# Row turns ahead of weight turns, and the low halves placed elsewhere, in the attention of an audio tower's second layer

## The diff under test

It alters the order of instructions on three engines and one wait; all the arithmetic stays. On TensorE the turns of rows k + 1 and k + 2 come ahead of the turn of the weights, and the weights' turn waits until the low halves of all rows turned so far are made. ScalarE's copies follow that order. On VectorE the low halves of rows k, k + 1, k + 2 come one behind each of the rotations 2, 3 and 4, and the low half of the output of chunk c - 1 is made at the end of chunk c, no longer behind the first two rotations of chunk c + 1.

```diff
--- before.py
+++ after.py
@@ -829,12 +829,12 @@
                     high(k)
                     normed(k + 2)
                 moved(c, 5)
-                if c:
-                    weights_turned(c - 1)
                 if inner:
                     high(k + 1)
                     high(k + 2)
-                if c == 0:
+                if c:
+                    weights_turned(c - 1)
+                else:
                     normed(k)
                     normed(k + 1)
                     high(k)
@@ -1250,9 +1250,9 @@
                                                Fm["kr"][d, s * SL:(s + 1) * SL], start=False, stop=s == 15)
                 ins.then_inc(f_sc, 1)
 
-            def turn(c, k):
+            def turn(c):
                 pe.wait_ge(f_s, c + 1)
-                pe.wait_ge(ln_lo, ready(2 * NT + k))
+                pe.wait_ge(ln_lo, ready(2 * NT + min(NT, GT * (c + 3)) - 1))
                 for w in range(4):
                     pe.wait_ge(f_pe, free(4 * c + w))
                     for g in range(G4):
@@ -1294,12 +1294,11 @@
                     project(c, j)
                     if inner and j == 4:
                         row_turn_l1(k)
+                if inner:
+                    row_turn_l1(k + 1)
+                    row_turn_l1(k + 2)
                 if c:
-                    turn(c - 1, k if inner else NT - 1)
-                if inner:
-                    for j in (k + 1, k + 2):
-                        pe.wait_ge(f_pe, ready(4 * (c - 1) + 2 + j % 2))
-                        row_turn_l1(j)
+                    turn(c - 1)
                 scores(c)
                 if c == 0:
                     for j in range(GT):
@@ -1309,7 +1308,7 @@
                     project(c + 1, 1)
                 if c:
                     weighted(c - 1)
-            turn(CH - 1, NT - 1)
+            turn(CH - 1)
             weighted(CH - 1)
 
             pe.wait_ge(wa_lo, UNITS + 1)
@@ -1902,8 +1901,6 @@
                 k = GT * (c + 1)
                 rotate(c, 0)
                 rotate(c, 1)
-                if c > 1:
-                    y_low(c - 2)
                 if c:
                     if c + 1 < CH:
                         group_stats(c + 1)
@@ -1911,12 +1908,9 @@
                     weights(c - 1)
                 for j in range(2, 5):
                     rotate(c, j)
-                    if j == 2 and 0 < c < CH - 1:
-                        low(k)
+                    if 0 < c < CH - 1:
+                        low(k + j - 2)
                 rotated(c)
-                if 0 < c < CH - 1:
-                    low(k + 1)
-                    low(k + 2)
                 if c == 0:
                     returned(GT + 2)
                     total_stats(GT + 2)
@@ -1925,7 +1919,7 @@
                     centred(c, range(k, k + GT))
                 else:
                     centred(c)
-            y_low(CH - 2)
+                    y_low(c - 1)
             dve.wait_ge(wa_hi, UNITS + 1)
             split_lo(wo[1][:].rearrange("p a b -> p (a b)"), wo_st, wo[0][:].rearrange("p a b -> p (a b)"), wa_lo)
             weights(CH - 1)
```

## The computation

```python
h = h + _L1_attn_ref(_layernorm(h, axis=-1), L1_attn_Wq, L1_attn_Wk, L1_attn_Wv, L1_attn_Wo)
...
N_HEAD, N_KV_HEAD, k = 16, 4, 32
Q = Q * cos + rotate_half(Q) * sin
K = K * cos + rotate_half(K) * sin
scores = jnp.einsum('bhqk,bhsk->bhqs', Q, K) / jnp.sqrt(jnp.float32(k))
scores = jnp.where(causal[None, None], scores, -jnp.inf)
A = jax.nn.softmax(scores, axis=-1)
Y = jnp.einsum('bhqs,bhsk->bhqk', A, V)
Y = Y.transpose(0, 2, 1, 3).reshape(B, T, D)
return Y @ Wo
```

## Where the time went without the edit

| | |
|---|---|
| median of 3 runs | 1490.66 us |
| time of the profiled execution | 1490.66 us |
| its span | 1488.9 us |
| PE busy | 1294.1 us (87%) |
| DVE (VectorE) busy | 916.9 us (62%) |
| ACT (ScalarE) busy | 629.9 us (42%) |
| POOL (GpSimd) busy | 259.4 us (17%) |
| mean granted TensorE clock, share of full speed | 0.933 |
| 1200 to 1230 us: PE, DVE, ACT busy | 25.84, 20.89, 11.22 us |
| 1230 to 1267 us: PE, DVE, ACT busy | 33.13, 26.23, 11.91 us |

### Profiler output for the unedited kernel

One profiled execution on the slowest core, in us unless ns is written; L12 is line 12 of the kernel. 1 busy time (PEld: TensorE's weight loads), 2 busy tenths in 40 slices (PEclk: granted clock), 3 DMA queues, 4 the chain that ended last, 5 costly groups with the idle time before them and its releaser, 6 DMA issues.

```text
span 1488.9 us, 30422 instructions
## 1 busy us (share of the span) xinstructions
PE 1294.1 (87%) x10676; PEld 825.1 (55%) x10690; DVE 916.9 (62%) x1918; ACT 629.9 (42%) x1066; POOL 259.4 (17%) x304
## 2 busy tenths in 40 slices
PE   6878899999999999995857999999994888668997
PEld 3436677777777777773524544444442556324443
DVE  5776365556566555658782545555335777688886
ACT  3444444344444434441513444444532333236664
POOL 2444000000000000000002333233335640010000
PEclk9997999999999999997688999999997898789999
DMA  5121343434344343521404776776434640000000
GB/s 184 59 76 43 101 171 136 180 136 184 116 152 170 135 180 136 184 85 43 173 1 154 260 276 235 275 259 228 135 114 124 94 66 3 2 0 8 22 21 32
DMA packets 42703, 184.26 MB, mean 124 GB/s; under 512 B 8688, under 2 KB 9200, under 8 KB 34832
## 3 DMA queue, kind: packets, MB, share of 16 engines
q0 software_dynamic: 19744, 95.41, 19.4%
q1 hardware_dynamic: 19440, 75.41, 14.4%
q10 hardware_dynamic: 3456, 12.58, 2.4%
HBM read 135.65 MB, written 47.73 MB: 123 GB/s over the span
## 4 chain that ended last, share of the span: by engine, by line
PE 56%; DVE 21%; issue 14%; ACT 4%; POOL 2%; DMA 2%; DVEq 1%; ACTq 0%; another core or an unknown queue 0%; POOLq 0%; SPq 0%
PE ps L919 14%; PE ps L921 14%; PE ps L920 14%; PE ps L1026 3%; PE ps L1009 3%; DVE ff L1997 2%; DVE amf L2004 1%; POOL rt_out L472 1%; PE ps L1042 1%; PE ps L1110 1%; PE ps L1343 1%; PE ps L1361 1%; PE ps L1127 1%; DVE nrm L1726 1%; DVE bst L1460 1%
## 5 line engine op out<-in xcount | busy, mean ns | idle before, releaser
L919 PE MATMUL ps<-nT_hi,wa_hi 128*128 128x368 f16 x448 | 148.3, 331 | 11.9 <-DVE wa_lo L1390 8.1
L920 PE MATMUL ps<-nT_lo,wa_hi 128*128 128x368 f16 x448 | 147.9, 330 | 0.0
L921 PE MATMUL ps<-nT_hi,wa_lo 128*128 128x368 f16 x448 | 147.6, 330 | 0.0
L1554 DVE TENSOR_TENSOR a<-sq,E 92x368 f32<-92x368 f32 x64 | 31.7, 535 | 136.3 <-ACT sq L690 136.3
L1726 DVE SCALAR_TENSOR_TENSOR nrm<-ps,xg,nrm 128x256 f32<-128x256 f32 x61 | 29.5, 484 | 133.1 <-ACT nrm L733 110.7
L502 POOL DMA_INDIRECT xg<-xrow,idx x61 | 61.1, 1002 | 276.2 <-PE ps L1110 108.9
L919 PE MATMUL ps<-wa_hi,nT_hi 128*92 128x128 f16 (+1 forms) x560 | 107.9, 237 | 0.0
L920 PE MATMUL ps<-wa_lo,nT_hi 128*92 128x128 f16 (+1 forms) x560 | 107.9, 237 | 0.0
L921 PE MATMUL ps<-wa_hi,nT_lo 128*92 128x128 f16 (+1 forms) x560 | 107.5, 236 | 0.0
L919 PE MATMUL ps<-wide,xT 128*128 x244 | 93.7, 384 | 12.0 <-issue 7.0
L702 ACT ACTIVATE yT_hi<-ps 128x368 f16<-128x368 f32 x64 | 27.9, 475 | 164.9 <-PE ps L1042 164.9
(11 more groups left out here) (308 smaller groups left out, 3340.4 us busy)
## 6 DMA issues: line engine op xcount, KB each, us to landing
we_st<-in_we POOLq DMA_DIRECT2D x16, 1536.0 KB, 6.8
wsp<-we_sp POOLq DMA_DIRECT2D x16, 1536.0 KB, 5.4
wide<-wsp SPq DMA_DIRECT2D x16, 1536.0 KB
yslot<-yt POOLq DMA_DIRECT2D x61, 256.0 KB
wq_st<-in_ffq SPq DMA_DIRECT2D x24, 512.0 KB, 6.2
wq_st<-in_ffq ACTq DMA_DIRECT2D x24, 512.0 KB
wide<-in_wa SPq DMA_DIRECT2D x10, 1024.0 KB, 4.8
xt<-in_x SPq DMA_DIRECT2D x12, 512.0 KB, 3.5
```

Source lines behind the costliest of these rows:

```text
L919: nc.tensor.matmul(dst, lhs[0], rhs[0], start=start, stop=False)
L920: nc.tensor.matmul(dst, lhs[0], rhs[1], start=False, stop=False)
L921: return nc.tensor.matmul(dst, lhs[1], rhs[0], start=False, stop=stop)
L1554: V.tensor_tensor(B["a"][0:AT, j], B["sq"][0:AT, j], B["E"][0:AT, 2 * j:2 * j + 2].unsqueeze(2).broadcast_to([AT, 2, REP, AT]), ALU.mult). ...
```

## On the chip

New time over old: 1.0113, so slower.

The changed kernel takes 1508.59 us (median of four runs, 1508.01 to 1509.94) against 1491.78 us before on the same chip: ratio 1.0113, 95% interval 1.0096 to 1.0131, so 16.8 us slower. Measured again, it took 1507.02 us against 1491.63 us: ratio 1.0103 (1.0073 to 1.0133).

A forecast was written before the change was run, and what follows sets the result against it. The prediction took VectorE and TensorE both as close to binding in the second layer's attention. Delays of 3.2, 5.9 and 2.7 us in chunks 1 to 3, 11.8 in all, less 1 us for the clock, gave 1501.5 us (1496.0 to 1505.5).

The forecast's parts named there:

- The output's low half ahead of the rotations: On VectorE, its subtraction (1.88 us) ahead of the next chunk's first two rotations loses about 2.7 us in chunks 2 and 3.
- The rows' low halves ahead of the queries, and the weights' turn behind them: Chunks 1 and 2: two low halves delay VectorE's queries 1.3 us; TensorE's later weights' turn delays scores another 1.9 us.
- clock term: On TensorE, idle time before the scores turns into a higher granted clock: 1 us taken off, an estimate.
- The sum: Attention of the second layer: 3.2 us for chunk 1, 5.9 for chunk 2, 2.7 for chunk 3, 11.8 in all.

The follow-up runs named there:

- second trace: No edit, each kernel traced again: the changed kernel measured 1507.02 us (stage 107.69 us), the kernel before 1493.27 us (stage 92.13 us).

## Review

### Why the prediction was wrong

The forecast was 1501.5 us, 10.8 us slower, in a range up to 1505.5 us. The kernel took 1508.59 us, 16.8 us slower than before (ratio 1.0113). Of the 7.1 us between the two, 1.1 us is the base: the kernel before stood at 1490.66 us when the forecast was made and at 1491.78 us with one more run. The other 6.0 us are the change. Its direction and its waits were foreseen; the step that failed is the one on the clock, 1 us taken off where several should have been added.

**Main cause.** The change puts work of VectorE ahead of what TensorE waits for, in three chunks one behind another, and TensorE's granted clock falls behind the longer waits. The stretch from the first chunk's row maximum to the fourth's grew from 92.9 us (92.1 in a second trace) to 105.4 and 107.7 us, by 12.6 to 15.6 us. Filling the long waits with useless matmuls, which keeps the waits and restores the clock, left 8.0 to 8.8 us of that and took 4.5 to 6.8 us away. With only the output's low half moved it took 97.8 us, and with only the row turns and their low halves moved 98.0 us. Neither is the whole cost.

**The output's low half ahead of the rotations: right in kind.** The prediction said that two rotations lose the wait that they filled, about 2.7 us in chunks 2 and 3. In the changed kernel VectorE began the weights of chunk 3 12.8 us after the row maximum (1238.58 to 1251.33 us), against 10.1 us before (1240.75 to 1250.89 us): 2.6 us. In chunk 2 the row statistics began 12.7 us after it against 10.6 us: 2.1 us. Between the second traces of the two kernels it was 4.2 us (13.7 and 9.5 us) and 4.1 us (13.8 and 9.6 us), so the 2.7 us lie within the spread of the traces.

**The rows' low halves ahead of the queries, and the weights' turn behind them: right in kind.** The prediction said that the low halves put the queries off by 1.3 us, and that TensorE, which turns the weights only behind the last low half, reaches the scores another 1.9 us later, both in chunks 1 and 2. From the start of the weights to the end of the queries VectorE took 12.7 and 13.3 us where it had taken 11.8 us, so 0.9 and 1.5 us more. TensorE did start the scores of chunk 2 3.0 us after the queries were ready (1231.48 to 1234.48 us), more than the 1.9 us: from the start of the weights' turn to the masks it took 3.6 us where the prediction had 3.2, and the masks took 1.4 us where they had taken 0.8, both at a granted clock of 0.50. In the second trace it was 2.3 us. With every long wait filled by useless matmuls, it was 1.1 us.

**The clock: wrong, and wrong in sign.** The prediction took 1 us off, for idle time that turns into a higher clock. No run shows that 1 us as a gain of the whole, and over the stage the opposite happened: the mean granted clock fell from 0.85 and 0.87 to 0.79 and 0.82. Before the change TensorE waited 1.55 us ahead of the scores of chunk 3, and they ran in 3.93 us at a granted clock of 0.94. After it TensorE waited 4.02 us, and the same scores took 7.04 us at 0.50, which is the lower of the two levels, 1.2 GHz; in the second trace they took 6.38 us at 0.56. With the wait filled by 24 matmuls of no use they took 3.77 us at a clock of 1.00, that is 2.4 GHz, while their start stayed at the same distance from the row maximum. This isolates 2.6 to 3.3 us for that one wait. Where the other long waits were filled too, these scores took 4.60 us at 0.80, which leaves 1.8 to 2.4 us. The Trainium skill, in "TensorE: Matmul & The Clock Gate", section "What's actually happening", says that the throttled clock is the default and that activity releases it. The 0.50 behind the 4.02 us wait agrees with that.

**What was right in the clock term.** In chunk 2 the scores themselves did get faster, 4.02 and 4.43 us against 4.85 and 5.49 us before. But they stand behind the weights' turn and the masks, which ran at 0.50 behind a wait of 3.25 us (the turn at 0.55 in the second trace), and the chunk as a whole had a mean clock of 0.78 and 0.82 against 0.83 and 0.89. In chunk 1 the scores took 4.14 and 5.28 us against 5.36 and 4.33 us, which shows no direction.

**The sum.** The prediction had 3.2, 5.9 and 2.7 us in chunks 1, 2 and 3, 11.8 us before its clock term. Over the first trace of the kernel before, the changed kernel's chunks took 1.1, 5.7 and 5.7 us more in one trace and 2.9, 5.9 and 6.0 us in the other: the miss lies in chunk 3, with its slow scores. With the long waits filled it was 1.5, 3.7 and 2.9 us, 8.0 us in all. The filled stage ran at a mean clock of 0.91 against 0.85 before the change, so 8.0 us is a lower bound for the waits. The changed kernel's stage was another 4.5 to 6.8 us longer. The 11.8 us of waits are thus not refuted. With the 2.6 to 3.3 us of chunk 3 in place of the 1 us taken off, the sum would be 14.4 to 15.1 us, in the midst of the 12.6 to 15.6 us that the stage measured.

**What the single profile hid.** The first trace of the changed kernel spans 1492.4 us, 3.5 us over the kernel before, and would pass for a small loss. There ScalarE lacked a wait of about 15 us, with no releaser on this core, that lies ahead of the stage in seven of eight traces of this kernel and its relatives: the stage began at 1164.2 us instead of 1172.3 to 1176.1 us. The second trace spans 1504.6 us, 15.7 us over the kernel before: 14.8 us in the stage, 1.9 us behind it, and 1.0 us less ahead of it.

**Still open.** The stage accounts for 12.6 to 15.6 of the 16.8 us. The rest is of the size by which the unchanged kernel's time behind the stage moved between two traces (222.8 and 225.1 us). Why ScalarE's wait ahead of the stage is missing in one execution wasn't found; it has the same code there in both kernels. How the clock falls within the scores with hardly a wait ahead of them (5.36 us at 0.80 in chunk 1 before the change) wasn't tested.

### What to carry to other kernels

An instruction that fills another wait is free only where it stands: before moving one, list what ran inside the wait that it leaves and what now stands behind the one that it enters. A new wait on TensorE can have two prices, its length and the clock of the matmuls behind it. Here the 128 score matmuls of chunk 3 took 3.93 to 4.54 us behind waits of 1.55 to 2.04 us and 6.38 to 7.04 us behind waits of 4.02 and 4.03 us, so work out the sum once with the burst at half clock too. And where executions differ ahead of the stage, compare the stage from mark to mark, not the spans.

### What the runs showed of the hardware

The same 128 score matmuls took 3.77 us at a granted clock of 1.00 and 7.04 us at 0.50. 24 matmuls that write nothing of use, put into a wait of 4.0 us, didn't put off the work behind them and made the chunk 2.6 to 2.9 us shorter; with more of them in the other long waits the kernel measured 1500.79 us where the changed kernel had 1507.02 and 1508.59 us.

In seven traces ScalarE stood still for 13.6 to 18.1 us, in two to four pieces put down to "remote", in a part of the program that the change leaves as it is, while GpSimd gathered rows from DRAM. One of the eight profiled executions had none of it, though GpSimd's gathers took as long there (19.4 us busy from 1104 to 1130 us, against 19.5 us before the change); its span was 12.2 us below that of the same kernel's other trace, 8.0 us of them ahead of the stage.
